# Perceiver block: weight map built on ScalarE over 128 partitions, another order of the first steps, residual rows added on TensorE

## The edit

The zeros of `pattern` and `to_bias` are written by VectorE in place of GpSimd. ScalarE takes a small activation early, and builds `by_last`, `by_gain` and `to_bias` from the loaded columns, which GpSimd did before. The products of the map with the second chunk of the weights contract over 128 partitions instead of 64; the added rows of the map are zero. TensorE's first transposes begin when the identity is there (consts_ready 3 in place of 4), and there are 19 instead of 24. The order of the steps of the first five pairs is another on GpSimd, ScalarE, VectorE and TensorE. In the last tile the products into the first accumulator end first, and each accumulator has its own semaphore for its end and for its copy, so the products with the value weights run by accumulator. TensorE adds x to the projection by a product with the identity; VectorE takes the statistics straight from PSUM, and ScalarE copies the sum to SBUF.

```diff
@@ -32,7 +32,7 @@
 SAFE = 60.0
 RING = 4
 KEEP = 6
-WARM_UP = 24
+WARM_UP = 19
 KEEP_UP = 2, 2, 4, 18, 24
 QUARTERS = 2
 
@@ -284,7 +284,10 @@
         probs_used = sem("probs_used")
 
 
-        uT_ready = sem("uT_ready")
+        u_ended = sem("u_ended")
+        uT_ready = [sem(f"uT_ready{c}") for c in range(2)]
+        x_taken = sem("x_taken")
+        x_copied = sem("x_copied")
         heads_in_psum = sem("heads_in_psum")
         o_ready = sem("o_ready")
         oT_in_psum = sem("oT_in_psum")
@@ -370,8 +373,6 @@
         @block.gpsimd
         def _(gp):
             gp.memset(ident[:], 0.0).then_inc(zeros_ready, 1)
-            gp.memset(pattern[:], 0.0).then_inc(zeros_ready, 1)
-            gp.memset(to_bias, 0.0).then_inc(zeros_ready, 1)
             gp.memset(minus_half[:], -0.5).then_inc(consts_ready, 1)
             gp.memset(ones_row[:], 1.0).then_inc(consts_ready, 1)
             gp.wait_ge(zeros_ready, 3)
@@ -424,23 +425,20 @@
                 keys_normed(p, r)
 
             power(1, 0, 1)
+            rows_rstd(0, 0)
+            power(2, 0, 1)
+            rows_rstd(1, 1)
             gp.wait_ge(cols_loaded, 16)
-            gp.tensor_scalar(by_last[:], pattern[:], ln_x_g[:, 1:2], None, ALU.mult).then_inc(map_scaled, 1)
-            gp.tensor_copy(to_bias[:, CX - 1::CX], ln_x_b[:, 0:1].broadcast_to([P, 2]))
-            gp.tensor_scalar(by_gain, ident[:], ln_x_g[:, 0:1], None, ALU.mult).then_inc(map_ready, 1)
-            rows_rstd(0, 0)
             gp.tensor_tensor(q_gain[:, 0:1], qn_g, kn_g, ALU.mult).then_inc(pool_step, 1)
             gp.wait_ge(pool_step, 1)
             gp.tensor_scalar(q_gain[:, 1:2], q_gain[:, 0:1], SCALE, None, ALU.mult).then_inc(gain_ready, 1)
-            power(2, 0, 1)
-            rows_rstd(1, 1)
             rows_rstd(2, 2)
             power(3, 0, H)
             keys_rstd(0, 0)
             keys_normed(0, 0)
             rows_rstd(3, 3)
+            keys_rstd(1, 1)
             rows_rstd(4, 4)
-            keys_rstd(1, 1)
             keys_normed(1, 1)
             gp.wait_ge(amax_ready, 1)
             gp.tensor_scalar(shift[:, 0:1], amax[:], -SCALE * DH, SAFE, ALU.mult, ALU.add).then_inc(pool_step, 1)
@@ -451,8 +449,8 @@
             gp.wait_ge(pool_step, 4)
             gp.tensor_tensor(bias[:], mask_f[:], shift[:, 1:2].broadcast_to([P, NT]), ALU.add).then_inc(bias_ready, 1)
             keys_rstd(2, 2)
+            keys_normed(2, 2)
             rows_rstd(5, 5)
-            keys_normed(2, 2)
             power(4, H, 2 * H)
             keys_rstd(3, 3)
             keys_normed(3, 3)
@@ -567,7 +565,13 @@
                     act.activation(e_own[:, a * 2 * P:(a + 1) * 2 * P], OWN_BANK[a][:, 0:2 * P], ACT.Exp,
                                    bias=shift[:, 1:2]).then_inc(own_probs, 1)
 
+            act.wait_ge(consts_ready, 3)
+            act.activation(wgt[:, 0:1], minus_half[:, 0:1], ACT.Copy)
             act.wait_ge(cols_loaded, 16)
+            act.wait_ge(zeros_ready, 5)
+            act.activation(by_last[:], pattern[:], ACT.Copy, scale=ln_x_g[:, 1:2]).then_inc(map_scaled, 1)
+            act.activation(by_gain, ident[:], ACT.Copy, scale=ln_x_g[:, 0:1])
+            act.activation(to_bias[:, CX - 1::CX], ln_x_b[:, 0:1].broadcast_to([P, 2]), ACT.Copy)
             act.wait_ge(map_scaled, 1)
             act.activation(by_last[0:CX, 1, CX - 1::CX], ln_x_b[0:CX, 1:2].broadcast_to([CX, 2]), ACT.Copy).then_inc(map_ready, 1)
             high_rows(0, 0)
@@ -583,47 +587,48 @@
             act.wait_ge(qkv_in_psum, 1)
             act.activation(qk_sq[:, 0], bank[1][:, 0:DL], ACT.Square).then_inc(qk_squared, 1)
             keys_squared(0, 0)
-            act.activation(q_rows, bank[1][:, 0:DL], ACT.Copy).then_inc(qk_ready, 1)
             rows_T(1, 1)
             keys_copied(0, 0)
+            act.activation(q_rows, bank[1][:, 0:DL], ACT.Copy).then_inc(qk_ready, 1)
             high_rows(2, 2)
+            keys_squared(1, 1)
+            rows_T(2, 2)
+            keys_copied(1, 1)
             act.wait_ge(wv_in_psum, 1)
             act.activation(wv[:, :, :, 0:DH], bank[7].rearrange("p (c h d) -> p c h d", c=2, d=DH), ACT.Copy).then_inc(wv_ready, 1)
-            keys_squared(1, 1)
-            keys_copied(1, 1)
-            rows_T(2, 2)
             keys_T(0, 0)
             act.wait_ge(qkv_in_psum, 2)
+            act.activation(v_own[:, :, 0:DH], bank[4][:, DL:2 * DL].rearrange("p (h d) -> p h d", d=DH),
+                           ACT.Copy).then_inc(v_own_ready, 1)
             act.activation(qk_sq[:, 1], bank[4][:, 0:DL], ACT.Square).then_inc(qk_squared, 1)
             high_rows(3, 3)
-            act.activation(v_own[:, :, 0:DH], bank[4][:, DL:2 * DL].rearrange("p (h d) -> p h d", d=DH),
-                           ACT.Copy).then_inc(v_own_ready, 1)
-            act.activation(own_k[:], bank[4][:, 0:DL], ACT.Copy).then_inc(qk_ready, 1)
             keys_squared(2, 2)
             keys_copied(2, 2)
-            high_rows(4, 4)
+            act.activation(own_k[:], bank[4][:, 0:DL], ACT.Copy).then_inc(qk_ready, 1)
             rows_T(3, 3)
             keys_T(1, 1)
+            high_rows(4, 4)
             act.wait_ge(bias_ready, 1)
             exponential(0, 0, 0)
-            exponential(0, 0, 1)
             high_probs(0, 0, 0)
-            high_probs(0, 0, 1)
             keys_squared(3, 3)
             keys_copied(3, 3)
+            exponential(0, 0, 1)
             rows_T(4, 4)
+            keys_T(2, 2)
+            high_probs(0, 0, 1)
+            high_rows(5, 5)
             exponential(1, 1, 0)
-            keys_T(2, 2)
-            high_rows(5, 5)
+            keys_squared(4, 4)
+            high_probs(1, 1, 0)
+            keys_copied(4, 4)
             exponential(1, 1, 1)
-            high_probs(1, 1, 0)
-            keys_squared(4, 4)
-            keys_copied(4, 4)
             run_pairs(act, two_pairs, FIRST, loop_end(KEEP), DRAIN, KEEP)
             drain(DRAIN)
 
-            act.wait_ge(probs_used, 2 * NP)
-            act.activation(uT[:, 0], U_BANK[0][:], ACT.Copy).then_inc(uT_ready, 1)
+            act.wait_ge(u_ended, 1)
+            act.activation(uT[:, 0], U_BANK[0][:], ACT.Copy).then_inc(uT_ready[0], 1)
+            act.wait_ge(u_ended, 2)
             act.wait_ge(experts_loaded[0], 16 * 8)
 
             def w2_high(n):
@@ -634,6 +639,8 @@
             w2_high(1)
             act.wait_ge(oT_in_psum, 1)
             act.activation(oT.rearrange("p c n -> p (c n)"), bank[2][:, 0:DL], ACT.Copy).then_inc(oT_ready, 1)
+            act.wait_ge(x_taken, 1)
+            act.activation(x_cur[0][:], bank[4][:, 0:DL], ACT.Copy).then_inc(x_copied, 1)
             for l in range(2):
                 act.wait_ge(xnT_in_psum, l + 1)
                 act.activation(latT[:].rearrange("p c n -> p (c n)"), bank[2][:, 0:DL], ACT.Copy).then_inc(xnT_ready, 1)
@@ -676,6 +683,9 @@
 
             def variance(src):
                 link(dve.bn_stats(stats[:], src))
+                variance_of(stats)
+
+            def variance_of(stats):
                 link(dve.bn_aggr(mean_var[:], stats[:]))
                 dve.tensor_scalar(pow_in[:, 0:1], mean_var[:, 1:2], LN_EPS, None, ALU.add).then_inc(var_ready, 1)
 
@@ -793,11 +803,13 @@
                 return dve.tensor_tensor(by_head, by_head, pow_out[:, half * H:(half + 1) * H].unsqueeze(2).broadcast_to([P, H, DH]),
                                          ALU.mult)
 
+            dve.memset(pattern[:], 0.0).then_inc(zeros_ready, 1)
+            dve.memset(to_bias, 0.0).then_inc(zeros_ready, 1)
             dve.memset(v_own[:, :, DH:DH + 1], 1.0).then_inc(v_own_ready, 1)
             dve.memset(x_hl[:, :, :, DC + CX - 1:DC + CX].bitcast(F32), 0.0)
             dve.memset(wv[:, 0, :, DH:DH + 1], 0.0)
             link(dve.memset(x_hl[:, :, :, ONE:DC].bitcast(F32), 1.0))
-            dve.wait_ge(consts_ready, 4)
+            dve.wait_ge(consts_ready, 3)
             dve.tensor_tensor(wv[:, 1, :, DH], ident[:, CX - 1:CX].broadcast_to([P, H]), ident[:, P - 1:P].broadcast_to([P, H]), ALU.add)
 
             dve.wait_ge(x_nat_loaded, 16)
@@ -812,71 +824,70 @@
             normalise(2, lat[1][:], lat[0][:]).then_inc(lat_ready, 1)
             rows_variance(1, 1)
             low_rows(0, 0)
-            rows_stats(2, 2)
-            rows_normed(1, 1)
             dve.wait_ge(wk_hi_ready, 1)
             dve.tensor_tensor(wk_lo[:], s_banks[:, 1:3, 0:DL], wk_hi[:].bitcast(F32), ALU.subtract).then_inc(prep_done, 1)
+            rows_normed(1, 1)
             low_rows_T(0, 0)
+            rows_stats(2, 2)
+            low_rows(1, 1)
             rows_variance(2, 2)
             dve.wait_ge(qk_squared, 1)
             mean_square(0)
-            low_rows(1, 1)
+            keys_summed(0, 0)
             rows_normed(2, 2)
-            keys_summed(0, 0)
             keys_mean(0, 0)
             low_rows_T(1, 1)
             rows_stats(3, 3)
             low_rows(2, 2)
-            rows_variance(3, 3)
```

(88 more changed lines are left out.)

## The program it belongs to

```python
def xattn(ctx, lat, mask, ...):          # HEADS 4, DIM_HEAD 64
    xn = layernorm(ctx, ln_x_g, ln_x_b)
    ln = layernorm(lat, ln_l_g, ln_l_b)
    q = ln @ Wq.T
    kv = jnp.concatenate([xn @ Wkv.T, ln @ Wlkv.T], axis=1)
    k, v = kv[..., :INNER], kv[..., INNER:]
    q, k, v = split_heads(q), split_heads(k), split_heads(v)
    qn, kn = rmsnorm(q, qn_g) * SCALE, rmsnorm(k, kn_g)
    attn = jnp.where(mask, einsum('bhid,bhjd->bhij', qn, kn), -max)
    out = einsum('bhij,bhjd->bhid', softmax(attn), v)
    return merge_heads(out) @ Wo.T + bo

x = x + xattn(ctx_768, _layernorm(x), mask_BxS2_bk0, ...)
x = x + moe_top1(_layernorm(x), ...)     # 8 experts, 256 -> 512 -> 256
x = x + moe_top2(_layernorm(x), ...)     # 8 experts, 256 -> 512 -> 256
```

## The kernel as it stood

| | |
|---|---|
| median of 3 runs | 362.73 us (362.66 to 363.5) |
| profiled execution | 362.77 us |
| its span in the profile | 361.0 us |
| PE busy | 350.8 us, 97% |
| PEld (weight load) busy | 308.1 us, 85% |
| DVE busy | 266.7 us, 74% |
| ACT busy | 292.2 us, 81% |
| POOL busy | 223.1 us, 62% |
| granted TensorE clock | 1.00 |

### Profiler output for the unedited kernel

How to read it: one execution, slowest core, us unless ns; L and a number is a source line. 1 busy time by engine, 2 the same in 40 slices (tenths; PEclk the granted TensorE clock), 3 DMA queues, 4 the chain that set the end, 5 groups by cost and what they waited for, 6 DMA issues and landing times. The chain is left out here.

```text
span 361.0 us, 9026 instructions
## 1 busy us (share of the span) xinstructions
PE 350.8 (97%) x2770; PEld 308.1 (85%) x2770; DVE 266.7 (74%) x783; ACT 292.2 (81%) x557; POOL 223.1 (62%) x191
## 2 busy tenths in 40 slices
PE   6889999999999999999999999999999999999996
PEld 5668888988888888888888888888888788998996
DVE  5879898888898888988888988888864333343854
ACT  2669898988899888889888989888897735883874
POOL 6578766656657557657667566566566050776475
PEclk9999999999999999999999999999999999999999
DMA  7743553335443335543311101010000000000000
GB/s 235 257 140 136 163 161 115 84 125 161 161 134 108 105 133 160 160 130 91 109 33 44 42 23 44 22 44 23 0 0 0 2 0 2 3 1 2 0 2 15
DMA packets 21591, 28.56 MB, mean 79 GB/s; under 512 B 1459, under 2 KB 17220, under 8 KB 21572
## 3 DMA queue, kind: packets, MB, share of 16 engines
q1 hardware_dynamic: 21248, 28.25, 25.5%
q10 hardware_dynamic: 324, 0.08, 0.1%
HBM read 28.20 MB, written 0.13 MB: 78 GB/s over the span
## 5 line engine op out<-in xcount | busy, mean ns | idle before, releaser
L406 POOL TENSOR_TENSOR k_rs<-k_ms,minus_half 128x8 f32<-128x8 f32 x49 | 88.4, 1803 | 81.9 <-DVE k_ms L745 81.9
L751 DVE TENSOR_TENSOR e_lo<-e_f,e_hi 128x512 fp32r<-128x512 f32 x98 | 67.3, 687 | 9.2 <-ACT e_hi L529 7.7
L522 ACT ACTIVATE e_f<-s_banks,bias 128x512 f32<-128x512 f32 x98 | 66.6, 681 | 5.7 <-PE s_banks L985 5.7
L529 ACT ACTIVATE e_hi<-e_f 128x512 fp32r<-128x512 f32 x98 | 61.6, 630 | 3.9 <-PE bank L1009 1.4
L739 DVE TENSOR_REDUCE k_ss<-k_sq 128x8 f32<-128x512 f32 x49 | 33.3, 680 | 33.1 <-ACT k_sq L503 33.1
L413 POOL TENSOR_TENSOR kn<-k_sb,k_rs 128x512 f32<-128x512 f32 x49 | 52.2, 1066 | 6.4
L967 PE MATMUL bank<-wk_hi,xT 128*128 128x256 f32 x196 | 53.6, 295 | 0.6 <-ACT kT L514 0.6
L985 PE MATMUL s_banks<-q,kT 64*128 64x128 f32 x784 | 50.5, 278 | 0.3 <-DVE q L845 0.3
L967 PE MATMUL bank<-wk_lo,xT 128*128 128x256 f32 x196 | 50.7, 280 | 0.0
L985 PEld LDWEIGHTS s_banks<-q,kT 64*128 64x128 f32 x784 | 45.7, 188 | 4.5 <-issue 4.5
L1004 PE MATMUL bank<-e_hi,x_hl 128*128 128x512 f32 x98 | 44.6, 455 | 0.0
(11 more groups left out here) (171 smaller groups left out, 764.3 us busy)
## 6 DMA issues: line engine op xcount, KB each, us to landing
x_in<-in_ctx SPq DMA_DIRECT2D x49, 192.0 KB, 2.4
w<-in_L_attn_W SPq DMA_DIRECT2D x8, 1024.0 KB, 6.1
w<-in_L_ffn_W SPq DMA_DIRECT2D x8, 1024.0 KB, 5.8
w<-in_wkvT SPq DMA_DIRECT2D x2, 256.0 KB, 5.6
w<-in_wlkvT SPq DMA_DIRECT2D x1, 512.0 KB, 6.5
w<-in_wqT SPq DMA_DIRECT2D x1, 256.0 KB, 4.6
woT<-in_woT SPq DMA_DIRECT2D x1, 256.0 KB, 6.8
x_nat<-in_x SPq DMA_DIRECT2D x1, 128.0 KB, 2.4
```

The lines of the kernel that those rows point to most:

```text
L406: gp.tensor_tensor(k_rs[:], k_ms[:], minus_half[:, 0:2 * H], ALU.pow).then_inc(k_rs_ready, 1)
L522: act.activation(e_f32[:, j].rearrange("p (a n) -> p a n", a=2), s_banks[:, 2 * (r % 2):2 * (r % 2) + 2, j * 2 * P:(j + 1) * 2 * P], ACT.E ...
L529: act.activation(e_hi[:, j], e_f32[:, j], ACT.Copy).then_inc(e_hi_ready, 1)
L751: dve.tensor_tensor(e_lo[:, j], e_f32[:, j], e_hi[:, j].bitcast(F32), ALU.subtract).then_inc(e_split, 1)
```

## Forecast, written ahead of the run

TensorE was taken to bound the kernel, its loop running without gaps, so gains at both ends count. Sum 1.2 + 0.6 + 0.6 + 0.4 + 0.2 = 3.0 us, less 0.2: 2.8 us, so 359.9 us, range 358.4 to 361.5.

## Timing with the edit

The kernel now needs 0.79% less time.

| | time | against the kernel before |
|---|---|---|
| before | 362.88 us (362.66 to 363.5) | |
| changed | 360.34 us (359.68 to 360.5) | ratio 0.9921, 95% interval 0.9904 to 0.9938 |

By the medians the change is worth 2.5 us, by the ratio 2.9 us (2.2 to 3.5). The two profiled spans are 361.0 and 358.7 us, 2.3 us apart. TensorE is busy for 350.5 us of the span after, against 350.8 us before: almost all of the gain is time in which it idled before.

A forecast was written before the change was run, and what follows sets the result against it.

The forecast's parts named there:

- the start: Ahead of the loop: map built on ScalarE starts about 1.2 us earlier, and the weights become its limit.
- the 128 partitions: Weight map products: without the change of row count each of two maps saves about 0.3 us, 0.6 in all.
- the chain of the latents: Fill: GpSimd gives the latents' scale earlier, so this chain keeps up; no size of its own.
- The order: Fill: new order of steps closes about half of TensorE's waits of 0.61 and 0.68 us, 0.6 us.
- a deduction of 0.2 us: Fill: taken off because DVE and ScalarE are nearly as full as TensorE and won't follow every shift.
- The tail: End of the kernel: residual addition off the serial chain, 0.4 us, and split accumulator wait, perhaps 0.2 us.
- The addition: End: VectorE's residual addition, 0.43 us, leaves a serial chain; the copy replacing it hides behind the statistics.
- The split wait: End: splitting the wait for the two accumulators gives perhaps 0.2 us, as own-latent products still stand in front.
- The other side: Query transposes ahead of third keys product make TensorE wait: about 362.7 or 363.5 us; chances 0.08 within 0.3%, 0.04 slower.

The follow-up runs named there:

- The start alone: Kernel before with zeros by VectorE, map built on ScalarE and 19 transposes begun at the identity; 361.98 us, ratio 0.9963.

## Review

### Why the sum of the prediction was right although most of its terms were not

The forecast was 359.9 us, 2.8 less than before, and 360.34 us was measured, 2.5 less by the medians. The main cause is the start and the 128 partitions of the weight map. With these two alone, in the old order of steps and with the old tail, the kernel took 360.51 us, ratio 0.9930 (0.9918 to 0.9943), which is 2.5 of the 2.9 us (2.2 to 3.5) that the whole change gives by its ratio of 0.9921. The start alone gave 1.3 us (0.9 to 1.8), the 128 partitions alone 1.3 us (0.9 to 1.7), and the two together 2.5 us, so they add up. The map is a serial stretch ahead of a loop that TensorE fills, so what is saved there passes to the end: the loop began 2.09 us earlier, at 32.70 instead of 34.79 us, and the spans differ by 2.3 us.

**The start, forecast 1.2 us: right by size, with a limit that changes from execution to execution.** It was said that ScalarE would have the map ready before the weights land at 6.05 us, and that the weights would become the limit. In the changed kernel the map was ready at 5.52 us, the weights landed at 6.05 and the first weight load of the map came at 6.18. In another execution of the same start, that of the kernel with the residual products moved forward, the weights landed at 6.45 us and the profile names them:

```profile
6.61 0.67 PE L1073 MATMUL s_banks<-w 128*128 128x256 f32 x2 [0.84 <-DMA w<-in_wkvT]
```

In the three other executions with this start the weights landed earlier. Twice, at 5.45 us, they were not the limit: once ScalarE released the map, at 5.57 us, and once the filler transposes ran right up to its first weight load at 5.76. In the third, at 5.75 us, transposes and weights ended within 0.03 us of each other. The map moved by 1.30 us with the start alone (7.27 to 5.97), where the weights landed 0.6 us before the forecast's 6.05, and by 1.06 us in the changed kernel (7.27 to 6.21). The forecast also left the transposes out. These are the rows of the kernel before:

```profile
2.95 4.13 PEld L945 LDWEIGHTS bank<-ident 128*128 128x128 f32 x24 [2.95 <-POOL rank L387]
5.71 1.28 ACT L572 ACT_TABLE_LOAD   x1 [5.71 <-POOL w L428]
```

The 24 transposes kept the weight loads busy to 7.08 us, so an earlier map by itself could have gained about 0.2 us; beginning them at 1.86 us and taking five away was needed for the rest. That is worked out from the rows, as no run took the two apart. ScalarE's table load, 1.28 us, used to begin at 5.71 us behind GpSimd's product, and the small early activation takes it to 3.14 us. The Trainium skill, page "ScalarE: Activation LUTs", section "What ACT_TABLE_LOAD costs", gives about 1283 ns for the load; the trace agrees with 1.28 us. The forecast also said that the chain of the latents keeps up. It did not quite: with the start alone TensorE waited 0.17 us for VectorE's normalised latents and 0.45 us for the split rows, and 0.39 us was lost again on the way to the loop.

**The 128 partitions, forecast 0.6 us: the mechanism was right, the size was half of what it is.** The step that failed is the price of a product without the change of row count. It was taken as half of 1.13 us, the duration of two products as a group. That is 0.54 us from the first start to the second (11.23 to 11.77) and then the whole second product of 0.59 us, although in a stream the next product starts before the one ahead of it has ended. What counts is start to start: 0.43 us with 128 rows throughout against 0.63 with the alternation. Four products in each of two maps save 1.6 us of spacing in place of 0.6; the 128 partitions alone shortened the way from the map to the loop by 0.99 us, so the other 0.6 did not get through to the loop, and the time fell by 1.3 us (0.9 to 1.7). The Trainium skill, page "TensorEngine Tiling (Array Packing)", section "Key Properties", says that changing the tiling mode drains TensorE. The trace fits that: the weight load of each 64-row product, and of the full one behind it, stands with 0.33 us of idle time ahead of it, as these lines of the kernel with the start alone show, and nothing of the kind stands ahead of the products at 0.43 us.

```profile
6.63 0.29 PEld L1053 LDWEIGHTS s_banks<-w 64*128 64x128 f32 x2 [0.33 <-issue]
7.26 0.30 PEld L1054 LDWEIGHTS s_banks<-w 128*128 128x128 f32 x2 [0.33 <-issue]
```

**The order, forecast 0.6 us: wrong in where it gains, and no term that adds.** It was said to close about half of two waits of TensorE, 0.61 us for ScalarE's copy and 0.68 us for the split rows of the fourth pair. With the new order alone these were 0.38 and 0.73 us, 0.18 us less in all and not 0.6, and in the changed kernel they are 0.39 and 1.21, 0.31 more than before. What the order closed were two waits that the forecast left out, these of the kernel before:

```profile
14.02 0.33 PE L945 MATMUL bank<-ident,xh 128*128 128x128 f32 x1 [0.49 <-DVE x_hl L726]
25.49 2.06 PE L985 MATMUL s_banks<-q,kT 64*128 64x128 f32 x32 [0.34 <-DVE q L845]
```

So with the new order alone the time fell by 1.0 us (0.5 to 1.6), and that it was near 0.6 was luck. With start and partitions already in, the order brought the ratio from 0.9930 to 0.9925, which the intervals don't tell apart from nothing, and the loop from 32.31 to 32.04 us. The three parts alone make 3.6 us and together 2.7 (2.3 to 3.2); the intervals of the three leave it open by the times whether they add, and the rows show where it is given back. TensorE's waits of 0.33 us and more between the first latent products and the loop sum to 2.12 us before and 1.11 with the order alone, 1.01 less; with start and partitions in they sum to 1.96 us in the old order and 1.61 in the new, 0.35 less.

The wait that grew is the one for the fourth pair, 0.73 us with the order alone and 1.21 in the changed kernel. VectorE is full there: in the changed kernel it has one operation behind another from 13.06 us up to this wait. The keys product ahead of the wait starts 1.80 us earlier than with the order alone (21.23 to 19.43), VectorE's normalised rows only 1.34 us earlier (20.61 to 19.27), and these 0.46 us are nearly all of the 0.48 by which the wait is longer. The forecast had this as a deduction of 0.2 us, for VectorE and ScalarE not following every shift: right in kind, and too small, as the sum fell short by 0.9 us (3.6 against 2.7).

What fills VectorE there is in part GpSimd. These are the operations behind the wait, first in the kernel before and then in the changed one:

```profile
22.42 1.22 POOL L413 TENSOR_TENSOR kn<-k_sb,k_rs 128x512 f32<-128x512 f32 x1
22.65 1.13 DVE L726 TENSOR_TENSOR x_hl<-xh,x_hl 128x126 fp32r<-128x126 f32 x1
...
20.48 1.04 POOL L414 TENSOR_TENSOR kn<-k_sb,k_rs 128x512 f32<-128x512 f32 x1
20.53 1.27 DVE L735 TENSOR_TENSOR x_hl<-xh,x_hl 128x256 fp32r<-128x256 f32 x1
```

VectorE's subtraction takes 1.27 us here, and 0.41 us at 11.43 us of the same timeline, where GpSimd is idle. It starts 0.05 us after GpSimd's product and ends 0.28 us after it. In the kernel before the second, smaller subtraction takes 1.13 us instead of 0.28, so either kernel loses 0.85 us to it, and it keeps the wait open in both without explaining why it grew. The Trainium skill, page "SBUF — State Buffer", section "Who interferes with whom", makes the ports that the two engines share an exclusive lock, and the trace agrees. It was argued from these rows; no run took GpSimd's product away there.

**The tail, forecast 0.6 us: wrong, it gave 0.06.** From the first product of the last tile to the first expert layer it took 10.40 to 10.43 us in the six executions with the old tail and 10.35 us in the changed kernel. With the old tail the otherwise changed kernel took 360.27 us, ratio 0.9925 (0.9912 to 0.9938), no worse than with the new one. The addition, 0.47 us from its start to the next, did go from the chain, and the copy in its place did hide behind the statistics, as forecast. Three things took most of it back that the forecast left out. In the last tile the product at 286.95 us starts 0.35 us after the one ahead of it instead of 0.23, since it now waits for the low part earlier, and the five products take 1.38 us up to the next step instead of 1.17, 0.21 more. The split wait, forecast as 0.2 us, gave 0.17 us from there to the reciprocal, since the own-latent products stand ahead of it in either kernel. The two products that bring in x and the bias stand where TensorE should take the heads: reciprocal to transpose 1.00 us (290.58 to 291.58) instead of 0.79 (292.71 to 293.50), 0.21 more. The stages in front of and behind the start of the statistics are another 0.14 us longer in all. Sum: 0.47 - 0.21 + 0.17 - 0.21 - 0.14 = 0.08 us, the 0.06 to 0.07 of the rows but for rounding. With the two products moved ahead of the own-latent products the way from the reciprocal to the transpose fell from 1.00 to 0.70 us, yet the stretch ahead of it grew by 1.2 us, and the kernel took 361.33 us.

**The other side.** The strongest case against was that the query's transposes, now ahead of the third keys product, would make TensorE wait. They start at 18.66 us in the changed kernel, 0.17 us after the product in front of them: there is no wait.

So the sum came out by luck and not because each term held: the start gave 1.3 us instead of 1.2, the 128 partitions 1.3 instead of 0.6 and the order 1.0 instead of 0.6, against a tail of 0.06 instead of 0.6 and a loss of 0.9 instead of 0.2 where the parts meet. That is 1.3 + 1.3 + 1.0 + 0.1 - 0.9 = 2.8 us, by figures most of which are known to about 0.5 us.

### What to carry to other kernels

Price an operation in a stream by the spacing of starts and not by the length of a group; here each change of row count cost 0.2 us, so a 64-row product between full ones cost 0.4 us more than one padded with zeros. An addition moved from VectorE to TensorE is free only if TensorE idles at that point: look at what the new product stands in front of. Parts that close waits ahead of the same loop need not add, as the next engine may be full; measure them alone and on top of one another before you trust a sum.

### What the runs showed of the hardware

The moment at which TensorE's pace rises at the start differs between the executions: about 4.8 us with the start and 128 partitions alone, about 6.1 in the kernel before and about 7.9 with 128 partitions alone. That spread is wider than any term of the sum. The windows of the weight loads in the kernel before (from and to us, length, busy us, count, granted clock, DMA share, GB/s) show the transposes at 3 in 0.4 us and then at 5, with those that reach over an edge counted in both:

```profile
5.80:6.20 0.40, 0.40 (x3) 1.00 1.06 288
6.20:6.60 0.40, 0.40 (x5) 1.00 0.91 284
```

The first fifteen transposes start from 3.0 to 6.0 us, 0.21 us apart, the last nine from 6.2 to 7.0, 0.10 apart, and a weight load falls from 230 to 139 ns. The granted clock reads 1.00 in both, so it doesn't tell the slow stretch. It looks like the pace of the lower clock all the same: in the profiled execution of the kernel with the residual products moved forward, where the column does fall to 0.50, the weight load of such a transpose takes 0.23 us, where the one at 22.09 us took 0.14:

```profile
22.32 0.23 PEld L963 LDWEIGHTS bank<-ident,x_hl 128*128 128x128 f32 x1
```

In the kernel with 128 partitions alone the slow pace held up to the map at 8.07 us. In the changed kernel it still held when the map began: its first product took 0.99 us up to the next (6.21 to 7.20), where the other kernels with 128 rows show 0.43 to 0.53, so that execution lost about 0.5 us of what the earlier start gives. The Trainium skill, page "TensorE: Matmul & The Clock Gate", section "What's actually happening", has TensorE start at the lower of its two clocks, 1.2 GHz, and rise to 2.4 GHz once it has been busy; the halving of the pace fits that.

In the profiled execution of the kernel with the residual products moved forward the granted clock fell to half, 1.2 GHz, inside the fill, after TensorE had waited 1.20 us for VectorE:

```profile
23.00:24.00 1.00, 1.00 (x6) 0.50 0.00 0
```

Its first sixteen score products took 2.08 us instead of 1.16, the stretch from the transposes at 22.03 us to the next keys product took 3.71 us (to 25.74) against 2.12 in the changed kernel (22.05 to 24.17), and this execution was the slowest of its seven, 363.12 us against a median of 361.33. The wait of 1.21 us in the changed kernel is of the same size and stands at the same place, and its clock stayed at 1.00; what tells the two apart stays open.
